# A graph network's edge scatters spread over three stages, its counts moved behind the first layer, and its tables built during the ranks

## The diff under test

The stores of the destination order leave the ranks: their places are kept in a table, and they are sent between the gathers of the mean layer, three for every two pairs, the last source stores after them. The source stores leave the counts: 72 are sent during the histogram, one more for every four columns of the ranks. The item tables are built at the start of the ranks, their turning over DRAM and the weights' loads happen during the ranks. The counts run after the mean layer. In the ranks TensorE gives out the next column's counts of one order before it waits for the other order. The first 48 groups of the mean layer's gathers are unrolled. In the attention hops TensorE loads its slot registers a step earlier, VectorE ahead of its waits, and in the last hop the order of the steps changes and the fill grows from 24 to 32 matmuls.

```diff
+SOURCES_FIRST = 72
+SOURCES_BEFORE = SOURCES_FIRST + EC // (RING // 2)
...
-def gather_rows(pool, graph, s, index, gathered, source, extra=0, field=OTHER, count=N_NODES):
+def gather_rows(pool, graph, s, index, gathered, source, extra=0, field=OTHER, count=N_NODES, between=None):
...
-    with pool.Fori(0, groups) as g:
+    fixed = 0 if between is None else TILES // RING
+    for pair in range(fixed * PAIRS):
+        pool.wait_ge(s[s["g_last"]], pair * 2 + 2)
+        gather(pair + PAIRS, 2 * pair % RING)
+        between(pair)
+    with pool.Fori(fixed, groups) as g:
...
+class Scatter:
+    LISTS = 20
...
+    def send(self, column):
+        part = self.sent // self.LISTS
+        if part >= 2 and self.sent % self.LISTS == 0:
+            self.pool.wait_ge(self.sems[part % 2], part // 2 * self.LISTS * 16)
+        self.pool.indirect_dma_start(self.target, bass.IndirectOffsetOnAxis(ap=self.place[:, column:column + 1], axis=0),
+                                     self.source(column), None).then_inc(self.sems[part % 2], 16)
+        self.sent += 1
...
@@ sort_edges @@
+                loads = load_weights(nc, sp, s_weights, w, parts, a)
+                sp.wait_ge(s_tab, 1)
+                tables.turn(nc, sp, graphs, item_rows, s_rows, s_table)
...
                 make(0, 0, s_hot2)
+                tables.make(dve, c, graphs, chain)
+                dve.drain().then_inc(s_tab, 1)
                 with dve.Fori(0, EC // RING) as g:
...
-                        dve.wait_ge(s_freed, step + 1)
                         dve.wait_ge(s_split, step + 1)
-                        dve.scalar_tensor_tensor(place[:, half], lane_i[:, half], float(ITEMS), item_i[:, half],
-                                                 ALU.mult, ALU.add).then_inc(s_placed, 1)
-
-            @block.scalar
-            def _(act):
...
+                        for o in range(2):
+                            dve.scalar_tensor_tensor(place[o][:, bass.ds(g * RING + half * HALF, HALF)], lane_i[:, half, o],
+                                                     float(ITEMS), item_i[:, half, o], ALU.mult, ALU.add)\
+                                .then_inc(s_placed, 1)
+                dve.wait_ge(s_table, 32)
+                tables.number(dve, graphs, chain)
...
+                def count_before(column, k, o):
+                    pe.wait_ge(s_hot2, column * 2 + (o + 1))
+                    pe.matmul(rank[o][0:EP, :], c.before[0:EP, 0:EP], onehot[0:EP, o, k, :], start=False,
+                              stop=True, skip_group_check=True).then_inc(s_rank, 1)
...
                         for o in range(2):
                             pe.wait_ge(s_read, column * 2 + (o + 1))
                             pe.matmul(rank[o][0:EP, :], c.not_before[0:EP, 0:EP], onehot[0:EP, o, k, :], start=False,
                                       stop=True, skip_group_check=True)
+                            count_before(column + 1, (k + 1) % RING, o)
...
+                for column in range(SOURCES_FIRST):
+                    sources.send(column)
+                for step in range(EC // HALF):
+                    pool.wait_ge(s_placed, 2 * step + 2)
                     for q in range(HALF):
...
+                        records.send(step * HALF + q)
+                    sources.send(SOURCES_FIRST + step)
+                records.finish()
+                sources.finish()
...
@@ mean_layer @@
-                gather_rows(pool, graph, s, index, gathered, x_in, extra=2)
...
+                def between(pair):
+                    for n in range(pair * 3 // 2, (pair + 1) * 3 // 2):
+                        if n < EC:
+                            by_dst.send(n)
+                        elif SOURCES_BEFORE + n - EC < EC:
+                            sources.send(SOURCES_BEFORE + n - EC)
+
+                gather_rows(pool, graph, s, index, gathered, x_in, extra=2, between=between)
+                by_dst.finish()
+                sources.finish()
...
@@ attention_hop @@
-                        at = slots_of(pe, pe_regs, o, h)
...
+                def find_slots(o):
+                    pe.load(pe_regs, graph.table[0:1, SLOT, bass.ds(o.item, OCT)])
...
-                    steps = [(part(aggregate, n), 1) for n in range(4)] + [
-                        (spread, 2), (part(fill, 24), 2), (look_up, 3), (part(fill, 4), 2), (part(turn_chances, 0), 2),
-                        (part(turn_chances, 1), 2), (part(fill, 4), 2)]
+                    steps = [(find_slots, 3)] + [(part(aggregate, n), 1) for n in range(4)] + [
+                        (spread, 2), (part(fill, 32), 2), (part(turn_chances, 0), 2), (part(fill, 4), 2),
+                        (part(turn_chances, 1), 2), (look_up, 3), (part(fill, 4), 2)]
...
@@ build @@
-                make_items(nc, c, graphs, item_records, item_rows)
-            load_weights(nc, c, w, a)
-            count_edges(nc, c, graphs, node_rows, relations, rel_source)
-            mean_layer(nc, c, by_src, w.l0, w.gamma, w.beta, w.eps, a["x"], a["x_turned"], x1)
+                combine_weights(nc, c, w, parts, by_src, item_records[0])
+            mean_layer(nc, c, by_src, w.l0, w.gamma, w.beta, w.eps, a["x"], a["x_turned"], x1, relations, edges,
+                       item_records[1], rel_source)
+            count_edges(nc, c, graphs, node_rows, relations, item_records[1], rel_source)
```

More of the change, by code:

```diff
@@ L87, in __init__ @@
         self.kind = sb("rel_kind", [1, CHUNKS], I32)
+class Edges:
+    def __init__(self, sb):
+        self.records = sb("dst_records", [EP, EC, FIELDS], F32)
+        self.place = sb("dst_place", [EP, EC], I32)
 class Phase:
@@ L253, in step, with __init__, finish @@
         self.eng.wait_ge(self.sem, self.count)
+class Scatter:
+    LISTS = 20
+    def __init__(self, pool, sems, target, place, source):
+        self.pool, self.sems, self.target, self.place, self.source, self.sent = pool, sems, target, place, source, 0
+    def send(self, column):
[5 more added lines that the diff above has]
+        self.sent += 1
+    def finish(self):
+        for k in range(2):
+            sent = sum(n // self.LISTS % 2 == k for n in range(self.sent))
+            if sent:
+                self.pool.wait_ge(self.sems[k], sent * 16)
 class Constants:
@@ L307, in _, with __init__, make, turn @@
                                               fill=0.0, base=0, pattern=[[-1, P]], channel_multiplier=1))
-def sort_edges(nc, c, arrays, graphs, relations, item_records):
+class Tables:
+    KEEP = 3
+    def __init__(self, ph):
+        self.ints = ph.sb("ints", [P, 2, 3, ITEM_CHUNKS], I32)
+        self.vals = ph.sb("vals", [P, 2, 4, ITEM_CHUNKS], F32)
+        self.tile_id = ph.sb("tile_id", [P, 2, ITEM_CHUNKS], F32)
+        self.base, self.end, self.tmp, self.tmp2 = (ph.sb(k, [P, ITEM_CHUNKS], F32) for k in ("base", "end", "tmp", "tmp2"))
+        self.junk = ph.sb("table_junk", [P, TILES + 1], F32)
+        self.gi = ph.sb("gi", [P, 2], I32)
+        self.rows_on = ph.sb("rows_on", [1, ITEMS // OCT, OCT], I32)
+    def make(self, dve, c, graphs, chain):
+        KEEP = self.KEEP
+        for o in range(2):
+            b = graphs[o].buckets
+            n = TILES
+            for q in range(ITEM_CHUNKS):
+                item = c.item_id[:, q:q + 1]
+                chain.step(dve.tensor_scalar(self.junk[:, 0:n], b["end"][:, 0:n], item, 0.0, ALU.is_le, ALU.add,
+                                             accum_out=self.tile_id[:, o, q:q + 1]))
+                for what, out in (("base", self.base), ("end", self.end)):
+                    chain.step(dve.scalar_tensor_tensor(self.junk[:, 0:n], c.iota[:, 0:n], self.tile_id[:, o, q:q + 1],
+                                                        b[what][:, 0:n], ALU.is_equal, ALU.mult,
+                                                        accum_out=out[:, q:q + 1]))
+            v = self.vals[:, o]
+            chain.step(dve.tensor_tensor(self.tmp[:], c.item_id[:], self.base[:], ALU.subtract))
+            chain.step(dve.tensor_scalar(v[:, KEEP, :], self.tmp[:], 0.0, None, ALU.not_equal))
+            chain.step(dve.tensor_scalar(v[:, LOAD, :], self.tile_id[:, o, :], float(TILES - 1), float(P), ALU.min, ALU.mult))
+            chain.step(dve.tensor_scalar(v[:, LAST, :], self.end[:], -1.0, 0.0, ALU.add, ALU.max))
+            chain.step(dve.tensor_tensor(self.tmp[:], self.end[:], c.item_id[:], ALU.subtract))
+            chain.step(dve.tensor_scalar(self.tmp[:], self.tmp[:], 1.0, None, ALU.is_equal))
+            chain.step(dve.tensor_tensor(self.tmp2[:], v[:, LOAD, :], c.spare[:], ALU.subtract))
+            chain.step(dve.tensor_tensor(self.tmp2[:], self.tmp2[:], self.tmp[:], ALU.mult))
+            chain.step(dve.tensor_tensor(v[:, STORE, :], self.tmp2[:], c.spare[:], ALU.add))
+            chain.step(dve.tensor_copy(self.ints[:, o, :, :], v[:, 0:3, :]))
+            chain.step(dve.tensor_scalar(self.gi[:, o:o + 1], b["end"][:, n - 1:n], float(RING - 1), None, ALU.add))
```

(132 more changed lines are left out.)

147 lines of the change are left out of this document (28 added, 119 removed).

## What the kernel has to compute

```python
x = layernorm(x + relu(layernorm(concat(segsum(weight * x[dst], src), x) @ W.T) * gamma + beta))   # mean layer
x = layernorm(x + rgcn2(relu(rgcn1(x))))     # mean over the edges of each of 16 relations, block-diagonal W[r]
x = layernorm(x + two_attention_hops(x))     # softmax over the edges of a source node, then unit norm
x = layernorm(x + interaction(x))            # ego @ W1.T + (neighbours + neighbours * x) @ W2.T, leaky, unit norm
```

## Where the time went without the edit

| what | before |
|---|---|
| median time of 3 runs | 7629.25 us |
| profiled execution | 7648.91 us, its span 7647.2 us |
| busy: PE, DVE, ACT, POOL | 6453.0, 5303.5, 4342.9, 4140.7 us |
| TensorE clock in the 40 slices of the page | 0.8, then 0.5 in slices 2 to 6, then 0.8 to 0.9 |
| between 600 and 700 us (ranks): busy PE, DVE, POOL | 62.41, 67.90, 79.58 us, clock 0.50 |
| between 1400 and 1500 us (mean layer): busy PE, DVE, POOL | 94.28, 86.57, 53.20 us, clock 1.00 |
| between 6000 and 6300 us (last hop): busy PE, DVE, ACT | 239.89, 230.29, 226.04 us, clock 0.82 |

### Its profile

The page is one execution under the profiler, slowest core; times in us unless marked ns, Lnnn a source line. Parts: engine busy times, 40 slices in busy tenths (PEclk is TensorE's granted clock), DMA queues, the critical chain, the costliest instruction groups (busy, mean ns, idle before and its releaser), DMA issues. The chain is left out here.

```text
span 7647.2 us, 176898 instructions
## 1 busy us (share of the span) xinstructions
PE 6453.0 (84%) x35916; PEld 5291.3 (69%) x36021; DVE 5303.5 (69%) x18418; ACT 4342.9 (57%) x14822; POOL 4140.7 (54%) x4564
## 2 busy tenths in 40 slices
PE   6665178999988989898999889898688777799999
PEld 2222178888866777677999777777566666688888
DVE  8766557888832555326777666666577777699998
ACT  0000006999932444326888656666577777677777
POOL 1777485555566666675555544444444444444444
PEclk8555558999999999999999988988888888899999
DMA  0000325666665666666777645555566666444444
GB/s 20 2 2 2 42 59 158 194 192 194 193 187 175 187 188 186 178 197 195 223 222 222 201 140 162 162 168 156 147 189 192 190 191 192 133 128 128 128 128 120
DMA packets 1224926, 1160.77 MB, mean 152 GB/s; under 512 B 314483, under 2 KB 1152523, under 8 KB 1224094
## 3 DMA queue, kind: packets, MB, share of 16 engines
q1 hardware_dynamic: 1067230, 943.02, 40.1%
q0 software_dynamic: 157632, 217.06, 12.2%
HBM read 946.93 MB, written 395.69 MB: 176 GB/s over the span
## 5 line engine op out<-in xcount | busy, mean ns | idle before, releaser
L535 POOL DMA_INDIRECT item_records<-sort_slot_rec,sort_place x400 | 476.8, 1192 | 280.3 <-issue 270.8
L209 POOL DMA_INDIRECT l_gathered<-x,l_index x402 | 474.3, 1180 | 230.1 <-POOL l_index L204 163.5
L209 POOL DMA_INDIRECT l_gathered<-in_x,l_index x402 | 468.5, 1165 | 230.0 <-POOL l_index L204 163.3
L209 POOL DMA_INDIRECT l1b_gathered<-messages,l1b_index x400 | 450.9, 1127 | 228.7 <-POOL l1b_index L204 162.4
L1689 POOL DMA_INDIRECT l2a_gathered<-x,l2a_index x424 | 454.1, 1071 | 188.9 <-issue 100.4
L1689 POOL DMA_INDIRECT l2b_gathered<-z,l2b_index x424 | 448.8, 1059 | 188.6 <-issue 102.0
L209 POOL DMA_INDIRECT l1a_gathered<-messages,l1a_index x400 | 421.8, 1055 | 228.7 <-POOL l1a_index L204 162.4
L843 PE MATMUL l_ps_b<-l_w,l_x_t 128*128 128x256 f32 x1592 | 419.7, 386 | 46.4 <-DMA l_x_t<-in_x_turned 45.8
L1277 PE MATMUL l1b_ps_b<-root,l1b_x_t 128*128 128x256 f32 x1600 | 425.9, 389 | 0.0
L513 PE MATMUL sort_ps_rank<-sort_onehot,not_before 125*125 125x392 bf16 x400 | 234.7, 587 | 215.9 <-DVE sort_junk L459 215.9
L1277 PE MATMUL l1a_ps_b<-root,l1a_x_t 128*128 128x256 f32 x1584 | 412.7, 383 | 0.7 <-DVE l1a_hot L639 0.4
(11 more groups left out here) (395 smaller groups left out, 20813.2 us busy)
## 6 DMA issues: line engine op xcount, KB each, us to landing
x<-l1b_result SPq DMA_DIRECT2D x400, 152.0 KB, 2.9
z<-l2a_result SPq DMA_DIRECT2D x400, 152.0 KB, 1.8
l2a_x<-x SPq DMA_DIRECT2D x53, 1024.0 KB, 6.0
l2b_x<-z SPq DMA_DIRECT2D x53, 1024.0 KB
l1b_x<-h SPq DMA_DIRECT2D x408, 128.0 KB, 3.2
l1b_res<-x SPq DMA_DIRECT2D x408, 128.0 KB, 3.2
l2b_res<-x SPq DMA_DIRECT2D x51, 1024.0 KB, 6.4
l_x_t<-in_x_turned SPq DMA_DIRECT2D x406, 128.0 KB
```

Source lines behind the costliest of these rows:

```text
L209: pool.indirect_dma_start(gathered[:, k, 0:D], None, source[0:count, :], bass.IndirectOffsetOnAxis(ap=index[:, k, :], axis=0), bounds_chec ...
L535: pool.indirect_dma_start(item_records[o][:], bass.IndirectOffsetOnAxis(ap=place[:, half, o, q:q + 1], axis=0), slot_rec[:, half, o, q, :] ...
```

## Expected

It took GpSimd's indirect stores to bound the kernel up to the ranks, and GpSimd to become the mean layer's bound; -115 - 70 - 20 + 205 - 55 = -55 us gave 7570 us, 8 times in 10 within 7430 to 7710.

## Timing with the edit

New time over old: 1.0073, so slower.

The changed kernel took 7695.92 us (median of 10 runs, 7665.88 to 7704.61) against 7638.97 us for the kernel before beside it (10 runs): a ratio of 1.0073, 95% interval 1.0059 to 1.0087. It is 0.7% slower, and the whole interval lies above 1; faster was forecast. The time lies inside the stated range of 7430 to 7710 us, but not on the side of the kernel before that was expected.

A forecast was written before the change was run, and what follows sets the result against it.

The forecast's parts named there:

- The forecast of the mean layer: Mean layer: one and a half stores more a pair make GpSimd the bound, 1.1 us a pair over 185 pairs, 205 us more.
- 0.3 us that constant addresses may save: Mean layer: constant addresses may save some 0.3 us a pair against the 2.3 us of added stores.
- 205 us were to come back: Ahead of the mean layer and in the counts: ranks 115 us less, phases behind them 70, counts 20.
- the 595 us that the stores' price gave: Ranks before the change: 400 indirect stores of 1.19 us plus 0.30 us issue each, about 595 us of GpSimd.
- 70 + 20: Phases between ranks and counts: 70 us back of GpSimd's 86.4 us of waits; counts losing their 200 source stores: 20 us back.
- the ranks would go at VectorE's pace: Ranks: with some 370 us of GpSimd left, VectorE sets the pace, about 455 us plus 26 for the item tables.
- the 55 us from the attention hops: Both attention hops: early slot register loads and the new order gain perhaps 55 us; TensorE waited 77.6 in 600 us.
- the added fill would eat part of the gain: Attention hops: the added fill takes part of the gain of perhaps 55 us; no size given for that part.
- a falling clock in the mean layer: Mean layer: gaps let TensorE's clock fall towards 0.5, losing 350 us instead of 205, about 7720 us; slower overall 0.28.

## Review

### Why the prediction was wrong

**The main cause.** The kernel got slower because the change puts 278 indirect stores (200 of the destination order, 78 of the source list) between the gathers of the mean layer, 1.5 a pair, where GpSimd had about 1.1 us to spare in a pair of 4.76 us (180.1 us of waits for TensorE over 168 pairs). A store there costs GpSimd 1.65 us, so a pair grew to 5.98 us, GpSimd became the layer's bound (0.6 us of waits for TensorE are left), and the layer went from 944.7 to 1159.2 us, 214.5 us more. With the same unrolled gathers and the stores behind them the layer took 942.5 us. With the destination stores back in the ranks and 128 source stores between the gathers it took 957.8 us, and the whole kernel 7619.84 us, a ratio of 0.9989 instead of 1.0073. With GpSimd memsets of 1.37 us in the places of the stores it took 1110.1 us, so 168 of the 217 us come with nothing moved between the gathers: it is mostly the engine's own time.

The Trainium skill, in "Perfetto Trace Analysis", section "DMA Instruction — SWDGE (GPSIMD)", says that the profiler's end of a DMA issued by GpSimd is the end of descriptor generation and not of the data movement. The trace agrees: a store is shown with 1.2 to 1.3 us (medians), and its data land 2.6 us (median) after the issue.

**The forecast of the mean layer was right**, in its mechanism and, by some luck, so closely in size. It said 205 us more, from 2.3 us of stores a pair (1.55 us each) less 0.9 us of slack and 0.3 us that constant addresses may save; 214.5 were measured. The stores cost 2.47 us a pair (1.65 each), the slack was 1.07 us in the steady stretch, and the two errors nearly cancel. The saving came out at 0.2 us a pair, and in another place than the wait between index copy and gather, which stayed at 0.81 to 0.85 us: the gathers got shorter (1.057 us on average instead of 1.165). Whether the constant addresses did that is open, for with 128 source stores between them the same unrolled gathers took 1.152 us.

**The ranks, the phases behind them and the counts brought less than forecast.** 205 us were to come back, 173 did (-116.2 + 35.7 - 92.9). The old rank reads had taken 583.0 us and not the 595 us that the stores' price gave, and the new ones took 466.8 us instead of 455. The histogram, beside which 72 source stores now run, ended 13 us later (its last sum at 167.3 instead of 154.5 us), for which the forecast had no term. The phases between the ranks and the messages, counts included, came out as forecast: 92.9 us back against 70 + 20. That the ranks would go at VectorE's pace held: VectorE was busy 385.85 of 450 us there, and GpSimd waited 140.5 us for its places.

**The step that failed is the 55 us from the attention hops.** It read 77.6 us of TensorE's waits for its slot registers in 600 us of the last hop as time on the path. They were idle time in the shadow of another chain. With the registers loaded early and the steps reordered, those waits were gone (none is left in the list between 5600 and 6600 us), and in their place TensorE stood 160.1 us waiting for ScalarE's chances, the softmax weights; the last hop took 1154.6 us instead of 1157.1. With the old hops put back, the kernel's ratio was 1.0068 against 1.0073. The trace of the kernel before already had the sign. Such a look-up began just as ScalarE began the chances that TensorE needs next, at 5909.34 and 5909.51 us (with the old hops put back at 6064.19 and 6064.42 us), so an earlier look-up would, it seems, only have moved the wait (start, duration, idle before):

```profile
5909.34 3.58 PE L1939 MATMUL l2b_ps_s<-l2b_head,l2b_hot_t 128*128 x16 [4.34 <-issue]
5909.51 0.35 ACT L1863 ACTIVATE l2b_chance<-l2b_ps_e,l2b_below 128x128 f32<-128x128 f32 x1
5914.02 1.91 PE L1926 MATMUL l2b_ps_e<-ident,l2b_chance 128*128 128x128 f32 x8
```

The remark that the added fill would eat part of the gain had the wrong sign as well: with the fill back at 24 matmuls the last hop took 1190.6 us, 36 more, at a granted clock of 0.79 instead of 0.86. So at equal fill the early loads and the new order lost about 32 us in the last hop instead of gaining, and the fill made up for it. Which of the two lost it is open, as the early loads were not run in the old order. The first hop spanned 1068 and 1086 us with its old code and 1078 to 1118 us with the new in these profiles; the ranges overlap, and a small loss there is neither shown nor ruled out.

**So the sign was lost in the sum.** Forecast were -205 us in front of the layer and in the counts, +205 for the layer and -55 for the hops. The measured terms of the two profiled executions are -173 for all in front of the layer and the counts, +214.5 for the layer, +9 for the hops and -8 elsewhere, +43 us in all; the medians differ by 57. The strongest way in which the time might end on the other side was named as a falling clock in the mean layer. It hardly did: the granted clock there was 0.96 between 900 and 1700 us, with TensorE busy for 646 of 800 us, against 1.00 in the layer before.

### What to carry to other kernels

Before work is moved into the gaps of an engine, multiply: what the gap holds in one turn of the loop (here 1.07 us a pair) against the whole price of what is put there, issue included (1.5 x 1.65 us). Up to the gap it was nearly free here (0.67 stores a pair cost 15 us in the layer), beyond it the layer grew by about what was left over (214.5 us over 185 pairs). A wait that heads an engine's list of waits is worth its time only if that engine ends last; otherwise removing it makes the next wait longer, as here, and the test is to undo that one part. Where a change has several parts, as the hop's had three, each is run by itself.

### What the runs showed of the hardware that was not expected

Filler matmuls on TensorE were worth more than they cost in the new order of steps: 32 instead of 24 in each of the last hop's octets raised the granted clock from 0.79 to 0.86 of full speed (the two levels are 1.2 and 2.4 GHz, so it is a mixture of both) and shortened the hop by 36 us. With the old order and 24 the clock was 0.81 to 0.82 and the hop as short as with the new order and 32.

A GpSimd memset held up VectorE here, an indirect DMA of GpSimd hardly did. VectorE in the kernel with the memsets, in order of time:

```profile
1405.18 0.34 DVE L664 TENSOR_SCALAR l_hot<-iota,by_src_meta 128x128 f32<-128x128 f32 x1
1405.44 0.47 DVE L822 SCALAR_TENSOR_TENSOR l_agg_t<-l_agg_t,by_src_keep,l_ps_a 128x256 f32<-128x256 f32 x1
1405.83 2.21 DVE L664 TENSOR_SCALAR l_hot<-iota,by_src_meta 128x128 f32<-128x128 f32 x1
1406.09 1.97 DVE L726 TENSOR_SCALAR l_outer_minus_mean<-l_outer_sum 128x2 f32<-128x2 f32 x1
```

GpSimd began two memsets at 1406.60 us (2.78 us together); the one-hot that takes 0.34 us otherwise lasted until 1408.04, about the end of the first memset, and what stood behind it in VectorE's queue shows the same end. Over 400 us of the layer the one-hot took 0.808 us on average in that kernel, 0.364 us with the stores between the gathers and 0.341 us in the kernel before.

The Trainium skill, in "SBUF — State Buffer", section "Who interferes with whom", says that VectorE in its two-port modes and GpSimd contend for a shared pair of ports, held for a whole instruction, so that the other blocks fully. The trace agrees in part: the one-hot ends with the memset rather than at a time of its own. But it is shown to start 0.77 us ahead of the memset, and no run here shows in which mode it ran or which of the two held the ports first.
